# Attention steps of a macaron block: TensorE's work sorted by the tiling of its array

**Profile.** How to read it: one execution, slowest core, us unless ns; L and a number is a source line. 1 busy time by engine, 2 the same in 40 slices (tenths; PEclk the granted TensorE clock), 3 DMA queues, 4 the chain that set the end, 5 groups by cost and what they waited for, 6 DMA issues and landing times.

```text
span 458.8 us, 9597 instructions
## 1 busy us (share of the span) xinstructions
PE 427.3 (93%) x2769; PEld 310.2 (68%) x2769; DVE 330.8 (72%) x1125; ACT 303.5 (66%) x814; POOL 252.8 (55%) x375
## 2 busy tenths in 40 slices
PE   2899978979999999999999999999999999899996
PEld 1586756756666786676777767667786676569784
DVE  6797678998988738997875599787838998533321
ACT  1475575867878737787786378787728787842553
POOL 4272526967767544775775278676646767700000
PEclk9999997999999999999999999999999999999999
DMA  6971060000010000001000000100000000000611
GB/s 186 244 225 52 20 211 1 1 0 2 1 47 2 0 3 1 3 1 49 1 0 1 0 0 1 46 1 0 0 1 0 1 0 1 1 1 10 174 46 46
DMA packets 24081, 15.85 MB, mean 35 GB/s; under 512 B 7086, under 2 KB 20844, under 8 KB 24044
## 3 DMA queue, kind: packets, MB, share of 16 engines
q1 hardware_dynamic: 24044, 15.44, 11.8%
HBM read 12.29 MB, written 1.05 MB: 29 GB/s over the span
## 4 chain that ended last, share of the span: by engine, by line
PE 69%; DVE 19%; issue 6%; ACT 2%; DVEq 1%; DMA 1%; POOL 0%
PE bank L957 12%; PE bank L941 11%; PE bank L927 10%; PE bank L805 7%; PE bank L966 7%; DVE x_norm L573 5%; PE bank L843 5%; PE bank L807 4%; PE bank L806 4%; PE bank L854 4%; DVE prob L687 3%; DVE stats L560 2%; PE bank L836 2%; DVE probT L702 2%; PE bank L812 2%
## 5 line engine op out<-in xcount | busy, mean ns | idle before, releaser
L378 POOL TENSOR_TENSOR prob<-prob,row_rec 128x512 f32<-128x512 f32 (+3 forms) x256 | 175.8, 720 | 90.0 <-DVE row_rec L694 90.0
L493 ACT ACTIVATE prob<-prob,neg_max 128x512 f32<-128x512 f32 (+3 forms) x256 | 141.6, 558 | 13.4 <-DVE neg_max L687 13.4
L687 DVE CUSTOM_DVE_ANT_0 prob<-bank,mask 128x512 f32<-128x512 f32 (+3 forms) x256 | 113.9, 483 | 1.2
L941 PE MATMUL bank<-ident,prob 128*128 128x128 f32 x640 | 92.5, 275 | 5.0 <-DVE probT L702 4.4
L941 PEld LDWEIGHTS bank<-ident,prob 128*128 128x128 f32 x640 | 73.7, 140 | 19.1 <-issue 3.9
L702 DVE COPY probT<-bank 128x512 f32<-128x512 f32 (+1 forms) x96 | 57.6, 600 | 28.2 <-PE bank L941 28.0
L957 PE MATMUL bank<-probT,v_sb 128*64 128x256 f32 (+3 forms) x512 | 76.0, 439 | 1.8 <-issue 1.8
L502 ACT COPY probT<-bank 128x512 f32<-128x512 f32 (+1 forms) x96 | 49.0, 510 | 27.8 <-PE bank L941 26.5
L957 PEld LDWEIGHTS bank<-probT,v_sb 128*64 128x64 f32 x512 | 34.3, 136 | 47.7 <-issue 42.6
L341 POOL TENSOR_TENSOR st_rstd<-st_var,half_pow 128x4 f32<-128x4 f32 x24 | 24.4, 1017 | 59.1 <-DVE st_var L568 59.1
L481 ACT ACTIVATE k_hi<-bank,consts 128x512 fp32r<-128x512 f32 x32 | 22.0, 687 | 46.2 <-PE bank L807 46.2
(11 more groups left out here) (78 smaller groups left out, 664.6 us busy)
## 6 DMA issues: line engine op xcount, KB each, us to landing
w_sb<-in_L_ffn_w SPq DMA_DIRECT2D x32, 256.0 KB, 3.7
x_res<-in_L_attn_resid_stream SPq DMA_DIRECT2D x4, 256.0 KB, 3.7
xcur_hi<-xT_hi SPq DMA_DIRECT2D x4, 256.0 KB, 2.5
xcur_lo<-xT_lo SPq DMA_DIRECT2D x4, 256.0 KB, 2.6
out_x<-x_res SPq DMA_DIRECT2D x4, 256.0 KB, 2.4
probT<-in_L_attn_W_q SPq DMA_DIRECT2D x1, 512.0 KB, 8.2
probT<-in_L_attn_W_k SPq DMA_DIRECT2D x1, 512.0 KB, 9.1
probT<-in_L_attn_W_v SPq DMA_DIRECT2D x1, 512.0 KB, 7.0
```

Source lines behind the costliest of these rows:

```text
L378: pool.tensor_tensor(chunk, chunk, row_rec[:, p % 2, s:s + 1].broadcast_to([P, P * (qi + 1)]), ALU.mult).then_inc(prob_ready, 1)
L493: act.activation(chunk, chunk, ACT.Exp, bias=neg_max[:, p % 2, s:s + 1], scale=-1.0, accum_out=row_sum[:, p % 2, s:s + 1]).then_inc(exp_do ...
L687: dve.tensor_tensor_reduce(prob[:, p % 2, h, Q_AT[qi]:Q_AT[qi] + w], src, mask[:, S - w:S], -SCALE, BIG, ALU.add, ALU.min, neg_max[:, p % ...
L941: ins = pe.transpose(PT[k % 2][:, at + (qi - key) * P:at + (qi - key + 1) * P], prob[:, p % 2, h, Q_AT[qi] + key * P:Q_AT[qi] + (key + 1) ...
```

**Old kernel.**

- time, median of 3 runs: 460.42 us (459.95 to 460.75)
- span of the profiled execution: 458.8 us
- TensorE matmul busy: 427.3 us, 93%
- VectorE / ScalarE / GpSimd busy: 330.8 / 303.5 / 252.8 us
- stretch of 240 us in the middle of attention: TensorE busy: 236.34 us
- same stretch: VectorE / ScalarE / GpSimd busy: 184.68 / 172.48 / 153.59 us
- same stretch: granted TensorE clock: 1.00
- from one step's 64x256 scores to the next step's, no output projection between: 9.48 us

**Computes.**

```python
x = _layernorm(resid_stream, ln_w, ln_b)
q = jnp.einsum('bsd,hde->bshe', x, W_q) + b_q
k = jnp.einsum('bsd,hde->bshe', x, W_k) + b_k
v = jnp.einsum('bsd,hde->bshe', x, W_v) + b_v
scores = jnp.einsum('bqhe,bkhe->bhqk', q, k) * scale
scores = jnp.where(causal, scores, -jnp.inf)
pattern = jax.nn.softmax(scores, axis=-1)
z = jnp.einsum('bhqk,bkhe->bqhe', pattern, v)
attn_out = jnp.einsum('bqhe,hed->bqd', z, W_o) + b_o
```

**Patch.** The order within a step is changed on all engines. On TensorE all 64-row scores come first (block order 1, 3, 2), then the 64-column product with V, then everything that uses the whole array: first-block scores, K, Q, V, and the six groups of transposes in a row. K and Q no longer go through the bank they shared with V but through two score banks, with semaphores of their own. VectorE, ScalarE and GpSimd follow in matching orders.

```diff
-    def misc(b, p, what):
...
+    QI_OF = (1, 3, 2, 0)
...
+        Q_BANK = SCORE[0]
+        K_BANK = SCORE[1]
...
@@ GpSimd @@
             def step(b, p):
                 g = b * NP + p
-                if not first(b, p, 1):
-                    divide(g - 1, p + 1, 1)
-                if not last(b, p):
-                    first_keys(misc(b, p, "k"), (p + 1) % 2)
...
                 divide(g, p, 0)
+                divide(g, p, 1)
+                if not last(b, p):
+                    first_keys(g * 2 + 3, (p + 1) % 2)
...
@@ ScalarE @@
-                if not last(b, p):
-                    qk_high(misc(b, p, "k"), k_hi, par, C_BK + nxt)
-                exp_chunk(g, p, 0)
-                exp_chunk(g, p, 1)
-                exp_chunk(g, p, 2)
+                late_z = p == 2 and not first(b, p, NP)
+                for s in range(6):
+                    exp_chunk(g, p, s)
+                if not first(b, p, 2) and not late_z:
+                    evac_z(*before(b, p, 2))
                 if not last(b, p):
-                    qk_high(misc(b, p, "q"), q_hi, par, C_BQ + nxt)
+                    qk_high(g * 2 + 3, k_hi, par, C_BK + nxt, K_BANK)
+                exp_chunk(g, p, 6)
+                exp_chunk(g, p, 7)
+                if not last(b, p):
+                    qk_high(g * 2 + 4, q_hi, par, C_BQ + nxt, Q_BANK)
                 if before_1:
                     evac_pt(*before(b, p, 1), 1)
-                exp_chunk(g, p, 3)
-                if before_1:
                     evac_pt(*before(b, p, 1), 3)
-                if not first(b, p, 2):
+                    evac_pt(*before(b, p, 1), 5)
+                if late_z:
                     evac_z(*before(b, p, 2))
-                for s in range(4, CPP):
-                    exp_chunk(g, p, s)
-                if before_1:
-                    evac_pt(*before(b, p, 1), 5)
...
@@ VectorE @@
-                if before_1:
-                    reciprocals(g - 1, par, 1)
+                for s in range(6):
+                    mask_max(b, p, s)
...
+                reciprocals(g, p % 2, 0)
...
+                mask_max(b, p, 6)
+                mask_max(b, p, 7)
+                if not last(b, p):
+                    qk_low(g * 2 + 3, k_lo, k_hi, par, C_BK + nxt, K_BANK)
+                    qk_low(g * 2 + 4, q_lo, q_hi, par, C_BQ + nxt, Q_BANK)
                 if after_first and p == 2:
                     add_out(b - 1, 1, misc(b, 2, "out"))
...
                 if not (last_b(b) and p >= 6):
                     half, t = (1, p - 2) if 2 <= p <= 5 else (0, (p - 6) % NP)
                     evac_v(t, half, misc(b, p, "v"))
...
+                if before_1:
+                    evac_pt(*before(b, p, 1), 0)
+                reciprocals(g, p % 2, 1)
+                if before_1:
+                    evac_pt(*before(b, p, 1), 2)
...
                 if before_1:
                     evac_pt(*before(b, p, 1), 4)
...
@@ TensorE @@
-                scores(b, p, 3)
-                if p == 2 and not first(b, p, NP):
-                    pe.wait_ge(misc_free, misc(b, p, "out"))
-                    out_proj((2, 3), MISC).then_inc(misc_full, 1)
+                pe.wait_ge(kq_ready, g * 2 + 2)
+                scores(b, p, 0)
+                if before_1:
+                    pe.wait_ge(s_masked, g * CPP)
                 scores(b, p, 2)
+                pe.wait_ge(s_masked, g * CPP + 2)
+                scores(b, p, 4)
+
+                if not first(b, p, 2):
+                    if first(b, p, 3):
+                        pe.wait_ge(v_first_read, 2)
+                    times_v(*before(b, p, 2))
+
+                pe.wait_ge(k0_ready, g * 2 + 2)
+                pe.wait_ge(s_masked, g * CPP + 4)
+                first_scores(p)
+                if not last(b, p):
+                    pe.wait_ge(s_masked, g * CPP + 6)
+                    project_qk(nb, nxt, 1, K_BANK)
+                    project_qk(nb, nxt, 0, Q_BANK)
...
-                if not last(b, p):
-                    project_qk(nb, nxt, 0, misc(b, p, "q"))
-                if before_1:
-                    transposes(*before(b, p, 1), 0)
-                    transposes(*before(b, p, 1), 1)
-                scores(b, p, 1)
-                if before_1:
-                    transposes(*before(b, p, 1), 2)
-                scores(b, p, 0)
-                if before_1:
-                    transposes(*before(b, p, 1), 3)
+                if p == 2 and not first(b, p, NP):
+                    pe.wait_ge(misc_free, misc(b, p, "out"))
+                    out_proj((2, 3), MISC).then_inc(misc_full, 1)
...
                     project_v(t, half).then_inc(misc_full, 1)
                 if before_1:
-                    transposes(*before(b, p, 1), 4)
-                    transposes(*before(b, p, 1), 5)
+                    for k in range(6):
+                        transposes(*before(b, p, 1), k)
```

More of the change, by code:

```diff
@@ L72, in misc @@
         if isinstance(b, int) and b == 0 and p < PEELED:
-            return 2 + 3 * p + (p > 3) + ("k", "q", "v", "x").index(what)
-        if p < 2:
-            return b * 26 + (2 + 3 * p + ("k", "q", "v", "out").index(what))
+            return p + (p > 3) + (what == "x")
+        if p == 1:
+            return b * 10 + (1 + (what == "out"))
         if p == 2:
-            return b * 26 + (9 + ("out", "k", "q", "v").index(what))
-        return b * 26 + (13 + 3 * (p - 3) + ("k", "q", "v").index(what))
+            return b * 10 + (3 + (what == "v"))
+        return b * 10 + (0 if p == 0 else p + 2)
+    QI_OF = (1, 3, 2, 0)
     NORMS = [(b, which) for pair in PAIRS_OF_SEQUENCES for which in (0, 1) for b in pair]
@@ L208, in macaron_kernel @@
         misc_free = sem("misc_free")
+        kq_full = sem("kq_full")
+        kq_ready = sem("kq_ready")
         qk_hi_ready = sem("qk_hi_ready")
@@ L309, in _ @@
             with sp.Fori(1, B) as b:
-                sp.wait_ge(misc_free, b * 26 + (misc(0, 6, "k") - 26))
+                sp.wait_ge(misc_free, b * 10 + (misc(0, 6, "v") - 10))
                 stage_x(b)
@@ L361, in _, with first_keys @@
             add_bo(2)
-            def first_keys(use, par):
-                pool.wait_ge(misc_free, use + 1)
+            def first_keys(count, par):
+                pool.wait_ge(kq_ready, count)
                 for k0, k in ((k0_hi, k_hi), (k0_lo, k_lo)):
@@ L375, in divide @@
                 for s in range(4 * half, 4 * half + 4):
-                    qi, h = TB - 1 - s // 2, s % 2
+                    qi, h = QI_OF[s // 2], s % 2
                     chunk = prob[:, p % 2, h, Q_AT[qi]:Q_AT[qi] + P * (qi + 1)]
@@ L389, in step @@
                 divide(g, p, 0)
+                divide(g, p, 1)
+                if not last(b, p):
+                    first_keys(g * 2 + 3, (p + 1) % 2)
                 if first(b, p, 4):
                     rstd(12 + p, p % 2)
-                if p in (2, 3) and not first(b, p, NP):
-                    rstd(b * 2 + (LOOP_NORMS - 2 + p - 2), p - 2)
+                if p in (2, 4) and not first(b, p, NP):
+                    rstd(b * 2 + (LOOP_NORMS - 2 + p // 2 - 1), p // 2 - 1)
             pool.wait_ge(head_rows_ready, 2)
-            first_keys(0, 0)
+            first_keys(1, 0)
             walk(pool, step)
-            divide(G - 1, NP - 1, 1)
             rstd(LOOP_NORMS + 2 * B - 2, 0)
@@ L448, in last_gelu @@
                     if f == 0 and k == 1:
-                        qk_high(0, k_hi, 0, C_BK, banks[4])
+                        qk_high(1, k_hi, 0, C_BK, banks[4])
                     for j in range(2):
@@ L465, in ffn @@
                 if f == 0:
-                    qk_high(1, q_hi, 0, C_BQ, banks[5])
+                    qk_high(2, q_hi, 0, C_BQ, banks[5])
                     load_table(ACT.Exp)
@@ L477, in high, with qk_high @@
                 act.copy(xT_hi[:, b, :], xT[:, b, :]).then_inc(xhi_ready, 1)
-            def qk_high(use, hi, par, col, bank=MISC):
-                act.wait_ge(misc_full, use + 1)
+            def qk_high(count, hi, par, col, bank):
+                act.wait_ge(kq_full, count)
                 act.activation(hi[:, par, :], bank[:], ACT.Identity, bias=consts[:, col:col + 1]).then_inc(qk_hi_ready, 1)
@@ L621, in x_low, with qk_low @@
                 dve.tensor_tensor(xT_lo[:, b, :], xT[:, b, :], xT_hi[:, b, :], ALU.subtract).then_inc(xlo_ready, 1)
-            def qk_low(count, lo, hi, par, col, bank=MISC):
+            def qk_low(count, lo, hi, par, col, bank):
                 dve.wait_ge(qk_hi_ready, count)
                 dve.scalar_tensor_tensor(lo[:, par, :], bank[:], consts[:, col:col + 1], hi[:, par, :],
-                                         ALU.add, ALU.subtract).then_inc(misc_free, 1)
+                                         ALU.add, ALU.subtract).then_inc(kq_ready, 1)
             norm_pair(0, (0, 2))
@@ L717, in step @@
                 after_first = not first(b, p, NP)
[L718 to L725, removed]
@@ L726, in step @@
```

(96 more changed lines are left out.)

**Effect.** The kernel now needs 25.1% more time.

The changed kernel takes 575.6 us (573.81 to 577.72, four runs) against 460.6 us: a ratio of 1.251, with a 95% interval of 1.2465 to 1.2549. The profiled execution spans 575.1 us, 116.3 us more than the one before.

A forecast was written before the change was run, and what follows sets the result against it. The prediction took TensorE to bound the kernel where the change acts, with the change laying one chain through the step. Growth of 2.2 us over some 31 steps, 68 us on 460.6 us, gave 528 us, range 500 to 548 us.

The forecast's parts named there:

- the step that failed: Attention steps with layer normalisation: VectorE's normalisation work adds a little in some steps, given no number.
- The main cause: Plain attention step: one chain delays VectorE's copy of the first transposed bank to about 9.8 us; TensorE's third group needs it.
- The growth of a plain step: Each plain attention step of 9.48 us grows by 2.2 us although its work shrinks; 68 us over some 31 steps.
- What the sorting saves: TensorE in each attention step: about three fewer tiling changes and two fewer first loads behind transposes save some 0.6 us.
- the slower transposes: Transposes in a row on TensorE go no faster than 0.12 us each; twenty take 2.4 us.
- the rival on the faster side: Copies find engines free, bank wait under 0.6 us: 0.4 us a step saved, kernel 448 us; chance of faster 0.06.

**Why the prediction was wrong in size.**

It forecast slower, 528 us in a range of 500 to 548 us; measured were 575.6 us against 460.6 us before. The longer plain step was forecast nearly right; the step that failed is the one that put the normalisations on VectorE at "a little".

**The main cause, forecast and confirmed.** With K and Q projected ahead of six groups of transposes in a row, one chain runs through the step: K full, ScalarE's high part of K, two short exponentials, high part of Q, VectorE's low part of Q, its copy of V, and only then its copy of the first transposed bank, which TensorE needs for the third group. In the trace TensorE waits 1.83 us there and a plain step takes 12.04 us instead of 9.48 us. With nothing changed but VectorE taking two copies ahead of V's, the wait fell to 0.35 us, the step to 10.73 us and the kernel to 526.55 us (one run). With the sorting kept and the transposes put between K, Q and V, no group of a plain step waited, the step took 9.68 us and the kernel 508.8 us: 66.8 of the 115 us went with K and Q first and the row of six, the clock that came back included, and not with the sorting.

**The growth of a plain step: nearly right.** Forecast 2.2 us, measured 2.56 us. K was full at 6.0 us of the step instead of 5.75 us, mostly for a 0.29 us wait in the scores that the forecast left out, and all behind it came that much later. Over 31 steps this is 79 us instead of 68 us.

**What the sorting saves: too large.** Forecast 0.6 us a step, or 0.4 us less the slower transposes; it entered only the rival on the faster side. Added up without the waits from the starts in one plain step, the step after takes 2.30 us for the value product, 2.56 us for short scores, K, Q and V, 2.42 us for twenty transposes at 0.12 us, and 2.05 us for the scores, together 9.33 us; before, 9.48 us. The saving is about 0.15 us, an estimate. The Trainium skill, "TensorEngine Tiling (Array Packing)", section Key Properties, says that a change of tiling mode drains TensorE, without a price. The trace agrees, with weight loads idle for 0.17 to 0.26 us at such changes; but three fewer of them brought only this much.

**"The normalisation on VectorE adds a little": the step that failed.** The steps outside the plain pattern lost 38.6 us on top of 2.56 us each; the forecast gave them no number. Three things were missed.
- Normalisations met GpSimd's divide. Four instructions of 1.11 us took 3.33 us, in the chain, and the wait in the transposes of such a step rose to 2.8 us. With them moved ahead of the divide, the wait was 1.83 us again and the kernel took 565.8 us, 9.8 us less, some 3 us of it in the first sequence, where this order was not changed. In the first sequence VectorE does this work, and the preparation of later sequences' input, at the end of the step, so that the next step's third block of scores waited 1.7 to 3.4 us for its masks in five of the steps; the first eight steps took 123.75 us instead of 83.45 us.
- TensorE's clock. Behind each wait of 2.8 us or more in the transposes the next scores ran at half pace, and behind some shorter ones; the granted clock fell to 0.82 in the first sequence and 0.92 to 0.94 in the others, where it had been 0.96 and 1.00. With six idle matmuls in the wait it was 1.00 in the last two sequences and the kernel took 568.2 us, 7 us less; in the first sequence it was still only 0.86. The forecast had no term for it.
- The turn of VectorE's loop. At two steps VectorE stood idle for 2.4 to 2.5 us ahead of the masks, most of that with the scores done, and TensorE waited for them; these two steps lost 5.4 us beyond the 2.56 us of a plain one, part of it at the low clock. Before, an idle time of 2.0 us stood there too, and the steps took only 0.6 us more than a plain one.

The two gains, 9.8 and 7 us, overlap: with the normalisations moved, the clock of the last two sequences also rose, from 0.92 and 0.93 to 0.95 and 0.98. They are not to be added.

**What stays open.** Spreading the transposes left the kernel 48 us slower than before. Of that 22.4 us lie in the later sequences: 8.5 us of these went when the normalisations were cut to 8 columns and moved, and about 6 us stand at the two turns of VectorE's loop. The 25.8 us of the first sequence are read from the trace only: TensorE waiting 21.9 us for VectorE's masks, and the clock low (0.87). With the normalisations cut they did not shrink (28.0 us). Why VectorE idles at the turn of its loop no run shows.

**What to carry to other kernels.**

Halving the changes of tiling was worth about 0.15 us of a 9.48 us step here, where TensorE was already kept busy; what the interleaved order bought is work for it while the other engines empty its banks. Before putting like work in a row, follow one output bank through the fixed order of the engine that copies it: the row goes at the pace of whatever that engine has been told to do first. And where TensorE no longer bounds a step, a chore of another engine that was free can become part of the step's length.

**What the runs showed of the hardware.**

GpSimd held up some VectorE instructions, the narrow ones too. Four tensor_scalar of 128x128 took 1.11 us alone and 3.33 us beside a divide of four tensor_tensor on GpSimd; four on 8 columns took 0.87 us alone and 1.94 us beside one. Others were not held: the low part of K took 0.75 us beside a divide, that of Q 0.75 us without one. GpSimd's divide took 3.18 us either way. The Trainium skill, "SBUF — State Buffer", section Who interferes with whom, says that a VectorE tensor_scalar in a two-port mode and a GpSimd instruction share a pair of ports, and that the later one to start blocks until the first is done. VectorE's side of the trace agrees (3.33 against 1.11 us); that GpSimd would wait in its turn, its 3.18 us do not show.

TensorE's clock fell behind every longer wait in the transposes and behind a few of the shorter. From the timeline of TensorE in the kernel after, a shorter wait, then a longer one, each with the scores behind it:

```profile
294.43 2.26 PE L939 MATMUL bank<-ident,prob 128*128 128x128 f32 x12 [1.84 <-DVE probT L704]
...
297.43 0.63 PE L919 MATMUL bank<-k_hi,q_lo 64*128 64x512 f32 x2
297.85 0.63 PE L919 MATMUL bank<-k_lo,q_hi 64*128 64x512 f32 x2
...
352.50 2.29 PE L939 MATMUL bank<-ident,prob 128*128 128x128 f32 x12 [2.82 <-DVE probT L704]
...
355.52 0.63 PE L919 MATMUL bank<-k_hi,q_lo 64*128 64x512 f32 x2
355.95 0.63 PE L919 MATMUL bank<-k_lo,q_hi 64*128 64x512 f32 x2
```

The 64x512 pairs start 0.42 to 0.43 us apart there, and 0.23 us apart in a plain step (309.92 and 310.15 us), behind a wait of 1.83 us: 1.2 GHz and 2.4 GHz. All seven waits of 2.8 to 3.0 us in the transposes were followed by scores at the low clock; of the fifteen waits of 1.8 to 2.0 us from 181 us on, three were followed by work at it (one by an output projection of 5.41 instead of 3.81 us). The Trainium skill, "TensorE: Matmul & The Clock Gate", section HAM oscillation — how this bites in real kernels, describes a loop in which each round's wait sends the clock down again; here that is seen behind the 2.8 us waits, and behind most waits of 1.83 us it is not.
